# Sending each token's row to its four chosen experts, instead of running all experts on all tokens

**Profiler page.** One profiled execution on the slowest core, in us unless ns is written; L12 is line 12 of the kernel. 1 busy time (PEld: TensorE's weight loads), 2 busy tenths in 40 slices (PEclk: granted clock), 3 DMA queues, 4 the chain that ended last, 5 costly groups with the idle time before them and its releaser, 6 DMA issues.

```text
span 1762.2 us, 28367 instructions
## 1 busy us (share of the span) xinstructions
PE 1672.9 (95%) x11094; PEld 1134.6 (64%) x11094; DVE 1113.1 (63%) x2369; ACT 766.2 (43%) x1597; POOL 372.2 (21%) x207
## 2 busy tenths in 40 slices
PE   5999999998899999876999999999999999999987
PEld 4566666666455555534687668766876676677666
DVE  4554445543612222246788988898888888888875
ACT  3544444444201111044555645564556455645551
POOL 0000000000000000052315431543253325332510
PEclk9999999999799999986999999999999999999999
DMA  3111111110011111041333233313331333233210
GB/s 106 36 48 43 30 49 48 49 42 12 6 45 32 32 36 36 16 132 46 66 76 77 52 86 77 74 50 86 82 70 49 91 82 66 53 91 82 58 14 31
DMA packets 194010, 99.35 MB, mean 56 GB/s; under 512 B 158435, under 2 KB 167907, under 8 KB 193878
## 3 DMA queue, kind: packets, MB, share of 16 engines
q1 hardware_dynamic: 193878, 97.54, 21.8%
HBM read 84.66 MB, written 8.65 MB: 53 GB/s over the span
## 4 chain that ended last, share of the span: by engine, by line
PE 49%; issue 43%; DVE 4%; ACT 1%; DMA 1%; SPq 1%; POOLq 1%; POOL 0%; DVEq 0%; ACTq 0%
PE ps L664 6%; PE ps L765 6%; PE ps L683 6%; PE ps L602 3%; PE ps L704 3%; PE ps L735 3%; PE ps L612 3%; PE ps L714 2%; PE ps L734 2%; PE ps L691 2%; PE ps L818 2%; PE ps L634 2%; PE ps L643 2%; PE ps L671 2%; PE ps L811 1%
## 5 line engine op out<-in xcount | busy, mean ns | idle before, releaser
L550 PE MATMUL ps<-xrT,w 128*128 128x512 f32 x400 | 182.3, 601 | 1.1 <-DMA w<-in_w 1.1
L1089 ACT ACTIVATE vs<-ps 128x256 f32<-128x256 f32 x128 | 49.1, 383 | 262.8 <-PE ps L704 258.4
L1717 POOL TENSOR_TENSOR qg<-qT,Ebc 128x1024 f32<-128x1024 f32 x32 | 75.0, 2364 | 393.2 <-PE ps L735 393.2
L1346 DVE TENSOR_TENSOR su<-ps,sg 128x512 f32<-128x512 f32 x44 | 30.4, 691 | 191.9 <-PE ps L550 191.9
L1297 DVE TENSOR_TENSOR ps<-ps,causal_neg 128x128 f32<-128x128 f32 x128 | 37.4, 292 | 164.6 <-PE ps L452 164.6
L1429 DVE SCALAR_TENSOR_TENSOR cv<-ps,cw,cv 128x1022 f32<-128x1022 f32 (+2 forms) x96 | 122.6, 1279 | 25.4 <-ACT cv L1036 21.5
L1027 ACT ACTIVATE sg<-ps 128x512 f32<-128x512 f32 x50 | 29.9, 597 | 250.2 <-PE ps L550 247.4
L664 PE MATMUL ps<-xnT,gv 128*128 128x512 f32 x256 | 120.9, 616 | 11.9 <-DVE cv L1429 11.4
L765 PE MATMUL ps<-wout,xT 128*128 128x256 f32 x512 | 127.2, 392 | 2.2 <-DVE total L1539 2.2
L550 PEld LDWEIGHTS ps<-xrT,w 128*128 128x128 f32 x400 | 77.1, 193 | 79.6 <-issue 76.0
L1440 DVE SCALAR_TENSOR_TENSOR cv<-ps,cw,cv 128x1022 f32<-128x1022 f32 (+2 forms) x96 | 122.5, 1277 | 5.7 <-ACT cv L1068 3.4
(11 more groups left out here) (219 smaller groups left out, 3543.5 us busy)
## 6 DMA issues: line engine op xcount, KB each, us to landing
dec<-grow_dram SPq DMA_DIRECT2D x32, 512.0 KB, 5.2
Ebc<-erow_dram SPq DMA_DIRECT2D x32, 512.0 KB, 4.9
wqk<-in_wqk SPq DMA_DIRECT2D x16, 512.0 KB, 3.8
w<-in_w SPq DMA_DIRECT2D x25, 256.0 KB, 2.7
wv<-in_wv SPq DMA_DIRECT2D x16, 256.0 KB, 2.6
wo<-in_wo SPq DMA_DIRECT2D x16, 256.0 KB, 2.7
gkq<-in_gkq SPq DMA_DIRECT2D x16, 256.0 KB, 2.7
gv<-in_gv SPq DMA_DIRECT2D x16, 256.0 KB, 2.7
```

The lines of the kernel that those rows point to most:

```text
L550: last = mm(ps[:, bank, :], w13[:, j % 3, k, part * P:(part + 1) * P], xrT[:, k, n * 512:(n + 1) * 512], start=(k == 0), stop=(k == HK - 1))
L1717: tt(qg[:, r], qT[:], Ebc[:, r], ALU.mult).then_inc(fl["g_qg"], 1)
```

**Timings so far.**

- time, median of 3 runs (range): 1762.07 us (1761.71 to 1766.79)
- the profiled execution, and its span: 1764.03 us, 1762.2 us
- busy share of the span: TensorE 95%, VectorE 63%, ScalarE 43%, GpSimd 21%
- 0 to 440 us (attention): TensorE 410.84, VectorE 201.38 us busy, granted clock 0.99
- 440 to 455 us (rows turned, router): TensorE 10.84, VectorE 3.80 us busy, clock 0.54
- 455 to 480 us: TensorE 23.83, VectorE 21.39 us busy, clock 0.94
- 480 to 744 us (experts): TensorE 262.57, VectorE 64.37, ScalarE 26.27 us busy, clock 0.99
- 744 to 800 us (the scan begins): TensorE 32.40, VectorE 28.97, GpSimd 31.70 us busy, clock 0.81
- 900 to 1700 us (scan): TensorE 792.57, VectorE 679.29, ScalarE 452.72, GpSimd 297.85 us busy, clock 1.00

**Reference program.**

```
hid = xn + causal_attention(rmsnorm(xn) * ln1)
x2 = rmsnorm(hid) * ln2                        # 1024 x 256
probs = softmax(x2 @ gate_w.T)                 # 16 experts
top_w, top_i = top_k(probs, 4); top_w /= sum(top_w)
g, u = split(x2 @ w1[e].T)                     # per expert e: 256 -> 2 x 176
down[e] = (silu(g) * u) @ w2[e].T              # 176 -> 256
routed = sum over the token's 4 chosen e of top_w[e] * down[e]
shared = (silu(x2 @ sg) * (x2 @ su)) @ sdown   # width 352
F = hid + routed + shared
```

**Change tried.** The shared expert keeps the old form (6 units). For the 16 experts each token's normed row is written to DRAM by indirect transfers, one per tile of 128 tokens and choice (32 in all), into a region of 1024 rows per expert (xs_dram). The regions are cleared first, 1 MB each, two per attention step in the first eight steps; the experts' weights are loaded once and stay in SBUF, eight experts during the later attention steps and eight after. Routing is done for each batch by itself, the first one within attention steps 9 to 13. Row counts come from matmuls with a triangular matrix; VectorE turns them into the row's place, and into a list of 47 slots, each one tile of 128 rows with its expert. For each slot SyncE loads the tile at an address from a register; TensorE turns it, multiplies it by the weights at an address from a register, turns the hidden rows and multiplies them down; the result goes back to DRAM (ys_dram). In the first eight steps of the scan GpSimd gathers the answers by 32 indirect transfers, and VectorE adds them with their weights. Unused rows are zero; the slots cover up to 47 tiles.

```diff
 E, I, TOPK, SHI = 16, 176, 4, 352
-FT = 25
-FG = 5
-EARLY = 6
+SHT = 3
+CAP = TOK
+SLOTS = TOPK * NT + E - 1
+RING = 6
+TURN, LOGIT, PLACE = 9, 10, 12
 NEG = -1.0e30
+IH = I // 2
...
+    xs_dram = nc.dram_tensor("xs_dram", [E * CAP + P, H], F32).ap()
+    ys_dram = nc.dram_tensor("ys_dram", [SLOTS * P, H], F32).ap()
...
+            def clear_rows(c):
+
+                rows = xs_dram[c * CAP:(c + 1) * CAP].rearrange("(p m) h -> p m h", p=P)
+                dma(rows, zeros[:].unsqueeze(1).broadcast_to([P, CAP // P, H])).then_inc(sm["m_zero"], 16)
+
+            def load_expert(e):
+                dma(we13[:, e, :], d["we13"][e].rearrange("p k n -> p (k n)")).then_inc(sm["m_we"], 16)
+                dma(we2[0:IH, e, :], d["we2"][e].rearrange("p k n -> p (k n)")).then_inc(sm["m_we"], 16)
 
             for k in range(B * PAIRS):
...
                     sp.wait_ge(sm["s_v"], 2 * k + 2)
                     dma(wv[:], d["wv"][(k + 1) % PAIRS]).then_inc(sm["s_ldv"], 16)
                 if k == 0:
...
                 if k + 1 < B * PAIRS:
                     sp.wait_ge(sm["s_o"], 2 * k + 2)
                     dma(wo[:], d["wo"][(k + 1) % PAIRS]).then_inc(sm["s_ldo"], 16)
...
+                if k == 0:
+                    sp.wait_ge(sm["s_eps"], 3)
+                    dma(xs_dram[E * CAP:], zeros[:]).then_inc(sm["m_zero"], 16)
+                if k < 8:
+                    clear_rows(2 * k)
+                    clear_rows(2 * k + 1)
+                else:
+                    load_expert(k - 8)
+            sp.wait_ge(sm["s_pv"], 4 * PAIRS)
+            for e in range(E // 2, E):
+                load_expert(e)
+
+            def load_rows(s):
+
+                if s >= RING:
+                    sp.wait_ge(sm["m_x"], s - RING + 1)
+                tile = sp.value_load(slot_tile[0:1, s:s + 1], min_val=0, max_val=E * CAP // P)
+                rows = xs_dram.rearrange("(q p) h -> p q h", p=P)[:, bass.DynSlice(tile, 1), :]
+                dma(xs[:, s % RING, :], rows.rearrange("p q h -> p (q h)")).then_inc(rows_in[s % RING], 16)
+
+            def store_rows(s):
+                sp.wait_ge(sm["m_yE"], s + 1)
+                dma(ys_dram[s * P:(s + 1) * P], yg[:, s % 4, :]).then_inc(rows_out[s % 4], 16)
+
+            sp.wait_ge(sm["r_rows"], 7)
+            sp.wait_ge(sm["m_scat"], 16 * TOPK * NT)
+            for s in range(RING):
+                load_rows(s)
+            for s in range(SLOTS + 4):
+                if s + RING < SLOTS:
+                    load_rows(s + RING)
+                if s >= 4:
+                    store_rows(s - 4)
             sp.wait_ge(sm["s_st"], 32)
             sp.wait_ge(sm["s_end"], 4)
...
                         last = mm(ps[:, 6 + i, kt * P:S], vt[:, kt, i * P:(i + 1) * P], probT[:, 4 * i + kt, kt * P:S],
                                   start=(kt == 0), stop=(kt == 3), skip_group_check=True)
                     last.then_inc(sm["s_pv"], 1)
+                    if i == 0 and k == TURN:
+                        turn_rows(0, 0)
+                    if i == 0 and k == LOGIT:
+                        route(0, 0)
+                    if i == 0 and k == PLACE:
+                        count_rows(0, 0)
+                if k == TURN:
+                    pe.wait_ge(sm["r_trE"], 2)
+                if k == LOGIT:
+                    pe.wait_ge(sm["r_lgE"], 1)
+                if k == PLACE:
+                    pe.wait_ge(sm["r_rows"], 2)
                 if k + 1 < B * PAIRS:
                     scores(k + 1, 0)
 
...
+            def gate_and_up(u):
+
+                j, n = u % SHT, u // SHT
+                if u == 0:
+                    pe.wait_ge(sm["f_ld"], 32 * SHT)
+                if u >= 2:
+                    pe.wait_ge(sm["f_act"], u - 1)
+                for part in range(2):
+                    for k in range(HK):
+                        last = mm(ps[:, 2 * (u % 2) + part, :], w13[:, j, k, part * P:(part + 1) * P],
+                                  xrT[:, k, n * 512:(n + 1) * 512], start=(k == 0), stop=(k == HK - 1))
+                    last.then_inc(sm["f_gu"], 1)
...
+            count_rows(1, 7)
+            gate_and_up(4)
+            down(2)
+            gate_and_up(5)
+            pe.wait_ge(sm["r_rows"], 5)
+            for u in range(SHT, 2 * SHT):
+                down(u)
+
...
+            def turn_slot(s):
+
+                pe.wait_ge(rows_in[s % RING], 16 * (s // RING + 1))
+                if s >= 2:
+                    pe.wait_ge(sm["m_xE"], s - 1)
...
+                    last = pe.transpose(ps[:, 2 + s % 2, k * P:(k + 1) * P], xs[:, s % RING, k * P:(k + 1) * P], ident[:])
+                last.then_inc(sm["m_x"], 1)
+
+            def expert_of(s):
+                return pe.value_load(slot_expert[0:1, s:s + 1], min_val=0, max_val=E - 1)
+
+            def expert_weights(table, e, k):
+                return table.rearrange("p e (k n) -> p e k n", k=2)[:, bass.DynSlice(e, 1), k, :].rearrange("p e n -> p (e n)")
+
+            def slot_gate_and_up(s, e):
+
+                pe.wait_ge(sm["m_xE"], s + 1)
+                if s >= 2:
...
+                    pe.wait_ge(sm["m_h"], s - 1)
+                for k in range(HK):
+                    last = mm(ps[:, s % 2, 0:2 * I], xsT[:, s % 3, k, :], expert_weights(we13[:], e, k),
                               start=(k == 0), stop=(k == HK - 1))
-            last.then_inc(sm["r_lg"], 1)
...
-                j, n = u // 2, u % 2
-                bank = ring_bank("sel", u)
-                mm(ps[:, bank, :], sel[:, j * P:(j + 1) * P], wT[:, n * 512:(n + 1) * 512],
-                   start=True, stop=True).then_inc(sm["f_s"], 1)
-
...
+            def turn_hidden(s):
+
+                pe.wait_ge(sm["m_h"], s + 1)
+                if s < 2:
+                    pe.wait_ge(sm["f_hid"], 4)
+                if s >= 2:
+                    pe.wait_ge(sm["m_tE"], s - 1)
+                for k in range(2):
+                    last = pe.transpose(ps[0:IH, 4 + s % 2, k * P:(k + 1) * P], hs[:, s % 2, k * IH:(k + 1) * IH], ident[:])
+                last.then_inc(sm["m_t"], 1)
+
+            def slot_down(s, e):
+
+                pe.wait_ge(sm["m_tE"], s + 1)
+                if s >= 2:
+                    pe.wait_ge(sm["m_yE"], s - 1)
+                for k in range(2):
+                    last = mm(ps[:, 6 + s % 2, 0:H], hsT[:, s % 2, k, :], expert_weights(we2[0:IH], e, k),
+                              start=(k == 0), stop=(k == 1))
+                last.then_inc(sm["m_y"], 1)
+
+            pe.wait_ge(sm["m_we"], 32 * E)
+            pe.wait_ge(sm["r_rows"], 7)
+            experts = [expert_of(s) for s in range(SLOTS)]
...
+            for s in range(SLOTS + 2):
+                if s < SLOTS:
+                    slot_gate_and_up(s, experts[s])
+                if s + 2 < SLOTS:
+                    turn_slot(s + 2)
+                if s >= 2:
+                    slot_down(s - 2, experts[s - 2])
+                if 1 <= s <= SLOTS:
+                    turn_hidden(s - 1)
...
+            def take_slot(s):
+                act.wait_ge(sm["m_x"], s + 1)
+                if s >= 3:
+                    act.wait_ge(sm["m_g"], s - 2)
+                fn(xsT[:, s % 3].rearrange("p k n -> p (k n)"), ps[:, 2 + s % 2, 0:2 * P], ACT.Copy).then_inc(sm["m_xE"], 1)
+
+            def slot_silu(s):
+                act.wait_ge(sm["m_g"], s + 1)
+                if s >= 2:
+                    act.wait_ge(sm["m_h"], s - 1)
+                fn(sgs[:, s % 2, :], ps[:, s % 2, 0:I], ACT.Silu).then_inc(sm["m_sg"], 1)
+
+            def take_output(s):
+                act.wait_ge(sm["m_y"], s + 1)
+                if s >= 4:
+                    act.wait_ge(rows_out[s % 4], 16 * (s // 4))
+                fn(yg[:, s % 4, :], ps[:, 6 + s % 2, 0:H], ACT.Copy).then_inc(sm["m_yE"], 1)
+
...
+            def places(b, bank):
+
+                tiles_b = slice(4 * b, 4 * b + 4)
+                dve.wait_ge(sm["r_lg"], 2 * b + 2)
+                if b:
+                    step(dve.tensor_copy(count[:], ps[:, bank, 4 * E:5 * E]))
+                tt(row_of[:, tiles_b], ps[:, bank, 0:4 * E].rearrange("p (t e) -> p t e", t=4),
+                   expert_base.unsqueeze(1).broadcast_to([P, 4, E]), ALU.add).then_inc(sm["r_rows"], 1)
+                dve.wait_ge(sm["r_rows"], 3 * b + 2)
+                step(tt(masked[:, tiles_b], chosen[:, tiles_b], row_of[:, tiles_b].unsqueeze(2).broadcast_to([P, 4, TOPK, E]),
+                        ALU.mult))
+                step(dve.tensor_reduce(place_f[:, tiles_b], masked[:, tiles_b], AX.X, ALU.add))
+                dve.tensor_copy(place[:, tiles_b], place_f[:, tiles_b]).then_inc(sm["r_rows"], 1)
+
...
-            dve.wait_ge(sm["f_dn"], 2 * FT)
-            dve.wait_ge(sm["g_tot"], 1)
-            for i in range(4):
-                rows = total[:, 2 * i:2 * i + 2, :].rearrange("p t h -> p (t h)")
-                tt(rows, ps[:, 4 + i, :], rows, ALU.add)
...
+            def slot_hidden(s):
```

(229 more changed lines are left out.)

400 lines of the change are left out of this document (199 added, 201 removed).

**After the run.** Run time went down by 3.0%.

The changed kernel takes 1712.0 us (median of 4 runs, 1705.81 to 1718.25), the kernel before 1764.43 us in the same comparison: a ratio of 0.970, 95% interval 0.9658 to 0.9743. The profiled execution took 1712.3 us.

What follows compares the result with a forecast made beforehand. TensorE was taken to bound the kernel in the expert stage. Terms of -95 + 58 + 8 + 7 + 6 + 8 gave -8 us, put at -20 because gaps should absorb part of the stalls: 1742 us, range 1660 to 1795.

Steps and rivals of the forecast that it cites:

- 0.5 us a tile for register addresses: Expert stage, each row tile: an assumed allowance that no row prices, raising a tile from 2.7 to 3.2 us.
- the parts of a tile: Expert stage: four gate/up records of 0.31 us, four down of 0.22 to 0.25, four transposes of 0.13: 2.7 us.
- 8 us in the scan: Scan: VectorE gets 32 more additions, 15 us of work at 679 of 800 us busy; 8 us counted on the path.
- the forecast's 214 us for the stage: Expert stage: from 438 us to an end near 652 instead of 747 us, 95 us saved.
- the serial path ahead of the loop: Before the tiles: squares, second half's routing, counting, 16 scatters, landing, first row load; some 57 us, covering the six units.
- Stalls behind clears: First eight attention steps: two 1 MB clears delay wqk about 9 us, stalling 7 to 8 us each, 58 us.
- The lower clock: Attention: a lower clock after the stalls, about 8 us.
- Expert weights: Attention: expert weights (540 KB) before the last seven loads cost 1 us each.
- Early routing: Attention: the early routing costs 6 us.
- The gaps of TensorE: Present gaps of TensorE should absorb parts of the stalls, moving the sum from -8 to -20 us.
- The rival that was feared: Tile loop and scatters: 1 us a tile for addresses, scatters twice as long, 24 + 21 us more, 1787 us; slower overall 0.28.

**Why the direction was right and the gain too small.**

The prediction was 1742 us, 20 under the profiled span of before; measured were 1712.0 us, 52 under the comparison's 1764.43. The direction came from the right balance: fewer rows against stalls in the attention. The gain was put too small because three costs were put too high: 0.5 us a tile for register addresses, the parts of a tile, and 8 us in the scan. One cost that the diff shows, a block of register loads ahead of the tile loop, was overlooked and took a part of that back. The attention's total fitted, by luck: its parts were wrong and cancel.

**The main cause of the gain: fewer rows, at 2.49 us a tile.** The expert stage, from the last addition of the attention to the scan, fell from 310.1 to 190.7 us. The 44 units that went took 5.6 us each, 246 us; the 47 tiles that came take 122.6 us with the loop's start and end (572.7 to 695.3). With all 128 tiles in the same form the stage took 372.5 us and the kernel 1891.36 us (one run): with nothing left out the form loses 62 us in this stage, and the 81 tiles not run are what pays.

**Missed: 0.5 us a tile for register addresses, the largest error.** It was an assumption without a row. With constant expert numbers the tiles came every 2.48 us, with numbers in registers every 2.49 us: in the loop a register address costs nothing that can be seen. TensorE's queue has one register instruction of 46 ns ahead of such a matmul, and the period does not show it. The other parts of a tile, four gate/up records, four down records and four transposes, had been put at 2.7 us and take 2.49. They were added up from busy times of records that overlap: by the same busy times a unit of the kernel before adds up to 6.0 us (8 x 0.45 + 8 x 0.25 + 0.39), not to the 5.6 that the prediction wrote down and that the trace has (25 units in 140 us). Scaled by 5.6 / 6.0, 2.7 us would be 2.5. Together the loop was put at 150 us, and the forecast's 214 us for the stage hold 7 more that no step names; it took 122.6 us: 34 us better, some 24 of them for the addresses and 10 for the parts.

**Missed: the serial path ahead of the loop, 57 us said, 68.1 measured.** The steps that the prediction named (routing of the second half, counting, 16 scatters, their landing, the first row load) take 50.9 us: with the register loads gone the loop started that long after the last addition. A scatter takes 1.26 us from one to the next (548.41 to 549.67), 1.3 had been assumed. What the prediction did not see is that the diff loads all 47 expert numbers before the first tile. TensorE fetches them at 0.66 us each, 30.9 us, and begins only when the list is there, at 541.8 us. The loop so starts 17.2 us later than the rows would let it. The loads also hid the scatters: with 12 of the second batch's 16 left out the loop started 67.3 us after the last addition instead of 68.1. The Trainium skill's page DMA: Bandwidth & Descriptors (Latency and other measured facts) puts a floor of about 600 ns under a tensor_load; by an estimate from that figure 47 of them would be 28 us. The trace has 0.66 us from one to the next and 30.9 us in all, near that estimate; the load's record by itself is shorter, 0.30 us, and its register instruction 0.15 us.

**Missed: 8 us for 32 additions and gathers in the scan.** The scan took 1015.1 us before and 1015.2 after. In 1010 us of it VectorE was busy 819.72 us before and 832.69 after, GpSimd 360.83 and 392.31, and TensorE 964.23 and 964.28. The work was sized about right (15 us said for VectorE, 32 records of 0.48 us), but TensorE sets the pace there, and 13 and 31 us of work disappear in the other engines' idle time. What was wrong is that a part of it was put on the path.

**The attention: the mechanism right, the total right by luck.** The clears do hold up wqk by the queue's order. With the clears issued behind the loads instead, the same 16 MB cost next to nothing: the attention ended at 450.3 instead of 504.6 us, and the kernel took 1656.31 us. The 13.3 us left over before's 437.0 us are 7.2 us of waits for wqk, 7.0 of them behind expert weights, and about 6 us more busy time of TensorE, the early routing's in it.

The terms of the prediction were 58 us of stalls, 8 for the clock, 7 for the expert weights and 6 for the early routing, less 12 for gaps: 67. The attention got 67.6 us longer, but by other parts:

- Stalls behind clears: 37.1 us, 4.6 in each of eight steps, not 58. A price of 1.1 us for each 256 KB had been read from two small loads and stretched to 2 MB, 9 us. Two clears cost less: they take 1.3 us of the queue to issue (104.33 to 105.64), and then wqk lands in 8.2 us instead of 3.8, 5.7 us in all, less the 1.2 us that wqk had to spare.
- The lower clock: 17.7 us, not 8. The wqk matmuls were busy 135.5 us against 117.8 before (120.4 with the clears moved). The first eight of their records behind each stall for clears took 5.1 to 6.7 us instead of 3.6, at a mean granted clock of 0.50 to 0.70: at first at the 1.2 GHz level, 0.50 (the longest record is 1222 ns, the median 592), then at full speed.
- Expert weights: 6.8 us, 7 said; in six steps, not seven.
- Early routing: the remainder, 6.0 us, 6 said.
- The gaps of TensorE that should have absorbed 12 us: before, TensorE was idle for only 3.1 us of the attention from 60 to 437 us.

The sum closes: 34 us from the loop, less 11 from the start, plus 8 from the scan make 31 us more than the 20 forecast, and 51.7 us is the difference of the spans. The rival that was feared, 1 us a tile for register addresses and scatters of twice the time, did not come: the addresses cost nothing and a scatter 1.26 us.

**What to carry to other kernels.**

Count what work is left out in rows and tiles, price the tile by the period of such work in a trace, since busy times of records that overlap add up to too much (6.0 us against 5.6 for a unit here), and let addressing by register be free where, as here, TensorE is the bound; but count every load of a value into a TensorE register at 0.66 us, and look where in the program it stands. SyncE's loads of its 47 tile numbers stand inside its loop, a record of 0.27 us for each tile, and TensorE waits for none of them there. That TensorE's own loads would hide in its loop too is not shown: no run moved them. A bulk transfer that nobody waits for still delays the small load behind it on the same queue: issue it right after the loads that matter, not ahead of them (54.3 us here). Work on an engine with slack costs nothing as long as the engine that sets the pace does not wait for it: 31 us more on GpSimd and 13 on VectorE left the scan as long as it was.

**What the runs showed of the hardware.**

- A number from SBUF into a TensorE register with bounds checked: records of 301, 146 and 18 ns, 0.66 us from one to the next, not overlapped in a run of 47.
- A register-addressed float32 matmul: one 46 ns register instruction, not seen in the time: the tile loop's period was 2.49 us with registers and 2.48 with constants.
- An indirect transfer of 128 rows of 1 KB: 0.96 us on GpSimd, 1.26 us from one to the next.
- Two clears of 1 MB ahead of a 512 KB load brought its landing from 3.8 to 8.2 us at the median, 8.9 at most, counted from the load's issue; with the clears behind it, the same 16 MB in all, it was 3.7 us in these steps.
- After eight stalls of 4.0 to 5.5 us the next eight float32 matmul records of 512 columns took 5.1 to 6.7 us instead of 3.6, at a granted clock of 0.50 to 0.70.
